# Graph layer with mixture of experts on one core: token turning moved ahead of the up product, two smaller moves in the DMA queues

## What was changed

Three things move. (1) In each round of the expert stage, `turn_x`, `high_x` and `low_x` of tile n+3 become the first work of TensorE, ScalarE and VectorE. (2) The pool weights are loaded by SyncE's queue behind the first chunk of x, no longer by ScalarE's, and the wait for the pool bias moves from TensorE to VectorE. (3) Of the very last group's maxima, the last part is stored as three columns and then one, each when it is ready.

```diff
@@ SyncE, first stage
                     load(xs[:, a:b, 0:D], x_v[:, a:b, :], s_x[c])
+                    if c == 0:
+                        load(w_nat, Wp.rearrange("(c p) k -> p c k", p=P), s_wp)
@@ SyncE, edge stage
                         for part in range(PARTS):
+                            if g == GROUPS - 1 and part == PARTS - 1:
+                                sp.wait_ge(s_fold, g * G + G + G - 1)
+                                sp.dma_start(run_v[:, COLS - STEPS:COLS - 1, :], run[:, k, G - STEPS:G - 1, :])\
+                                  .then_inc(s_rst[k], 16)
...
-                            sp.dma_start(run_v[:, bass.ds(g * G + part * STEPS, STEPS), :],
-                                         run[:, k, part * STEPS:(part + 1) * STEPS, :]).then_inc(s_rst[k], 16)
+                            first, steps = part * STEPS, STEPS
+                            if g == GROUPS - 1 and part == PARTS - 1:
+                                first, steps = G - 1, 1
+                            sp.dma_start(run_v[:, bass.ds(g * G + first, steps), :],
+                                         run[:, k, first:first + steps, :]).then_inc(s_rst[k], 16)
@@ ScalarE, first stage
-                act.dma_start(w_nat, Wp.rearrange("(c p) k -> p c k", p=P)).then_inc(s_wp, 16)
-                act.dma_start(bp_b[:, :], bp.partition_broadcast(P)).then_inc(s_wp, 16)
+                act.dma_start(bp_b[:, :], bp.partition_broadcast(P)).then_inc(s_x[1], 16)
@@ VectorE, first stage
-                    dve.wait_ge(s_x[c], 16 if c < 4 else 32)
+                    dve.wait_ge(s_x[c], 32 if c in (1, 4) else 16)
...
-                dve.wait_ge(s_wp, 32)
@@ TensorE, first stage
-                pe.wait_ge(s_wp, 32)
+                pe.wait_ge(s_wp, 16)
@@ ScalarE, expert stage
                     n = it * RING + u
+                    if more_x:
+                        high_x(n + X_AHEAD, u + X_AHEAD)
                     if more_h:
                         turned = it * 2 + (u + H_AHEAD) // 2
                         gelu(n + H_AHEAD, 0)
                         high_h(n + H_AHEAD, u, 0, e[u + H_AHEAD], turned)
                         gelu(n + H_AHEAD, 1)
-                    if more_x:
-                        high_x(n + X_AHEAD, u + X_AHEAD)
-                    if more_h:
                         high_h(n + H_AHEAD, u, 1, e[u + H_AHEAD], turned)
                     weigh(it, u, e[u])
@@ VectorE, expert stage
                     n = it * RING + u
+                    if more_x:
+                        low_x(n + X_AHEAD, u + X_AHEAD)
                     if more_h:
                         bias_h(n + H_AHEAD, u % 2, e[u + H_AHEAD])
                         low_h(n + H_AHEAD, u % 2, 0, e[u + H_AHEAD])
-                    if more_x:
-                        low_x(n + X_AHEAD, u + X_AHEAD)
-                    if more_h:
                         low_h(n + H_AHEAD, u % 2, 1, e[u + H_AHEAD])
                     bias_y(n, u, e[u])
@@ TensorE, expert stage
                     n = it * RING + u
+                    if more_x:
+                        turn_x(n + X_AHEAD, u + X_AHEAD, it + (u + X_AHEAD) // RING)
                     if more_h:
                         up(n + H_AHEAD, u % 2, e[u + H_AHEAD])
-                    if more_x:
-                        turn_x(n + X_AHEAD, u + X_AHEAD, it + (u + X_AHEAD) // RING)
                     down(it, u, e[u])
```

More of the change, by code:

```diff
@@ L534, in _ @@
                 for k in range(2):
-                    sp.wait_ge(s_rst[k], 16 * PARTS * (GROUPS // 2))
+                    sp.wait_ge(s_rst[k], 16 * (PARTS * (GROUPS // 2) + k))
                 sp.wait_ge(s_w2s, 16 * NEXP)
@@ L656, in _ @@
                 for k in range(2):
-                    pool.wait_ge(s_rst[k], 16 * PARTS * (GROUPS // 2))
+                    pool.wait_ge(s_rst[k], 16 * (PARTS * (GROUPS // 2) + k))
                 pool.wait_ge(s_ep, 1)
```

## What the kernel has to compute

```python
def gnn(feat, weight, src, dst, W_pool, b_pool, W_self, b_self, W_neigh, b_neigh):
    h = relu(feat @ W_pool.T + b_pool)                       # 3125 x 256
    m = h[src] * weight                                      # 53125 edges
    neigh = segment_max(m, dst)                              # 0 where a node has no edge
    return feat @ W_self.T + b_self + neigh @ W_neigh.T + b_neigh

def ffn(x, Wg, bg, W1, b1, W2, b2):                          # 8 experts, 256 -> 1024 -> 256
    top_w, top_i = top_k(x @ Wg + bg, 2)
    w_dense = sum(one_hot(top_i) * softmax(top_w)[..., None], axis=1)
    for e in range(8):
        h = gelu(x @ W1[e] + b1[e])                          # erf form
        out = out + w_dense[:, e:e + 1] * (h @ W2[e] + b2[e])
    return out

x = x + gnn(layernorm(x), ...)
x = x + ffn(layernorm(x), ...)
```

## Baseline

| | us |
|---|---|
| time, median of 3 runs | 1032.56 |
| lowest and highest run | 1030.52, 1035.5 |
| the profiled execution's own time | 1033.42 |
| its span in the trace | 1031.7 |

### Profiler output for the unedited kernel

How to read it: one execution, slowest core, us unless ns; L and a number is a source line. 1 busy time by engine, 2 the same in 40 slices (tenths; PEclk the granted TensorE clock), 3 DMA queues, 4 the chain that set the end, 5 groups by cost and what they waited for, 6 DMA issues and landing times. The chain is left out here.

```text
span 1031.7 us, 16756 instructions
## 1 busy us (share of the span) xinstructions
PE 699.0 (68%) x3651; PEld 446.9 (43%) x3652; DVE 694.3 (67%) x1694; ACT 491.4 (48%) x1061; POOL 629.1 (61%) x585
## 2 busy tenths in 40 slices
PE   3934544545545676676764676189999999999994
PEld 2622222223223343343332565146666666666663
DVE  4756877888788898676665456756666666666662
ACT  2523544544554555454444133445555555555552
POOL 6777777777777777777776441135544555445532
PEclk9965555555555555555555698589999999999998
DMA  7887788888988988776766499368877778878663
GB/s 247 266 297 247 266 275 286 296 293 270 325 291 252 331 307 286 224 251 218 238 221 213 116 396 306 96 138 129 131 122 124 128 130 134 127 124 132 115 101 44
DMA packets 203020, 219.03 MB, mean 212 GB/s; under 512 B 136259, under 2 KB 166426, under 8 KB 200662
## 3 DMA queue, kind: packets, MB, share of 16 engines
q1 hardware_dynamic: 168644, 144.42, 47.0%
q0 software_dynamic: 32272, 71.54, 28.4%
q10 hardware_dynamic: 2050, 2.49, 0.7%
HBM read 105.82 MB, written 85.09 MB: 185 GB/s over the span
## 5 line engine op out<-in xcount | busy, mean ns | idle before, releaser
L642 POOL DMA_INDIRECT arena<-h_rows,arena x379 | 385.8, 1018 | 117.2 <-issue 81.1
L1046 DVE SCALAR_TENSOR_TENSOR arena<-arena,ps 128x256 f32<-128x256 f32 x416 | 197.1, 474 | 120.8 <-ACT ps L780 114.2
L780 ACT ACTIVATE ps<-arena 128x256 f32<-128x256 f32 x416 | 187.5, 472 | 184.7 <-DMA arena<-h_rows,arena 144.3
L1488 POOL DMA_INDIRECT xs<-ffn_in,q_tok x56 | 81.9, 1462 | 159.6 <-DVE xs L1608 73.9
L1681 PE MATMUL ps<-arena,xs 128*128 x672 | 157.7, 385 | 29.5 <-DVE xs L1608 29.4
L1619 DVE SCALAR_TENSOR_TENSOR xs<-ps,k,arena 128x512 f32<-128x512 f32 x112 | 83.9, 751 | 76.8 <-PE ps L1681 76.7
L1496 POOL DMA_INDIRECT out_dram<-xs,q_tok x56 | 88.4, 1579 | 54.0 <-ACT xs L1572 50.1
L1625 DVE SCALAR_TENSOR_TENSOR xs<-xs,sh 128x512 f16<-128x512 f32 x112 | 84.2, 751 | 51.3 <-ACT xs L1564 45.1
L1681 PEld LDWEIGHTS ps<-arena,xs 128*128 128x128 f16 x672 | 66.1, 99 | 109.3 <-issue 48.6
L1556 ACT ACTIVATE xs<-xs 128x512 f32<-128x512 f32 x112 | 69.6, 621 | 60.3 <-DVE xs L1619 60.3
L1564 ACT ACTIVATE xs<-xs,sh 128x512 f16<-128x512 f32 x112 | 80.2, 716 | 21.2 <-ACT xs L1556 21.0
(11 more groups left out here) (263 smaller groups left out, 1163.6 us busy)
## 6 DMA issues: line engine op xcount, KB each, us to landing
running_max<-arena SPq DMA_DIRECT2D x104, 512.0 KB
arena<-in_L_ffn_W_dram SPq DMA_DIRECT2D x16, 1024.0 KB, 6.5
w_parts<-arena SPq DMA_DIRECT2D x8, 1024.0 KB, 11.1
arena<-h_rows,arena POOLq DMA_INDIRECT x379, 4.2
arena<-w_parts SPq DMA_DIRECT2D x5, 1024.0 KB, 8.8
arena<-in_L_ffn_b_dram SPq DMA_DIRECT2D x8, 512.0 KB, 7.4
early_columns<-arena SPq DMA_DIRECT2D x4, 896.0 KB, 5.1
h_rows<-arena SPq DMA_DIRECT2D x25, 128.0 KB, 4.0
```

Source lines behind the costliest of these rows:

```text
L642: pool.indirect_dma_start(gath[:, s, :], None, h_dram, bass.IndirectOffsetOnAxis(index, 0), bounds_check=last_h, oob_is_err=False)\
L780: act.activation(scaled(g, s), gath[:, s, :], ACT.Copy, scale=col(w_e, g * G + s)).then_inc(s_scaled, 1)
L1046: dve.scalar_tensor_tensor(out=run[:, k, s, :], in0=before, scalar=col(flag, g * G + s), in1=scaled(g, s), op0=ALU.add, op1=ALU.max).then_ ...
L1488: pool.indirect_dma_start(tg[:, n % RING, :], None, x2_dram, bass.IndirectOffsetOnAxis(q_tok[:, n:n + 1], 0), bounds_check=last_tok, oob_i ...
```

## Forecast, written ahead of the run

It took a loop through the ordered lists of ScalarE and VectorE, 6.83 us a round, to bound the changed kernel, with TensorE waiting. Sum: 1032.6 + 36 - 4 = 1065 us, range 1050 to 1077.

## Timing with the edit

Slower: a run takes 3.4% more time than it did.

| | before | after |
|---|---|---|
| median, us | 1031.54 (4 runs) | 1066.35 (4 runs) |
| lowest to highest | 1028.84 to 1035.50 | 1065.22 to 1067.27 |
| profiled execution's own time, span | 1033.42, 1031.7 | 1067.27, 1065.5 |
| first bias_y, last bias_y in the span | 689.5, 1019.0 | 687.2, 1052.9 |

The ratio is 1.0335, 95% interval 1.0311 to 1.0359: the change costs 3.4%. (The median of before had another run added since the prediction.

A forecast was written before the change was run, and what follows sets the result against it.

The forecast's parts named there:

- Bound before: the loop, not an engine: Expert stage before: a loop from up product through gelus and low_x back sets the 6.16 us round; TensorE busy about 5.5.
- The new loop: Expert stage: ScalarE's and VectorE's in-order lists close a loop from bias_y through low_x, bias_h and low_h back, 6.83 us.
- the 0.14 added by judgement: Expert stage, second gelu to second low_h: without high_x in the gap, 1.53 us should become about 0.1 to 0.2 longer.
- The cost of the rounds: Expert stage: each round 0.67 us longer than before, over 54 rounds a cost of 36 us.
- The pool weights: First stage: weights arrive some 3 to 4 us sooner, cutting ScalarE's 7.07 us idle; 3 us credited.
- The split last store: End of the edge stage: splitting the store shortens one transfer, saving about 1 us.
- The other side: Expert stage: TensorE's 5.5 us sets the round, saving up to 32 us: 997 us, 1015 if half; chance of faster 0.12.

## Review

### Why the prediction was right

**The main cause.** The slowdown of 3.4% is a new wait in the expert stage: VectorE takes low_x (the low fp16 part of the tokens three tiles ahead) first in a round, and low_x waits for ScalarE's high_x, which is behind the weighting of the tile just finished. The two biases of the next tile, whose product is ready, queue behind it. That closes a loop through both ordered lists of 6.85 us, where the old loop through the up product took 6.11; the stage grew by 36.2 us. It is shown from both sides. With the order of the expert rounds alone changed the kernel took 1068.6 us against 1031.3. With the changed kernel's low_x moved behind the two biases on VectorE, and nothing else, it took 992.0.

The Trainium skill, page "TensorE: Matmul & The Clock Gate", section "Architectural detail: the array is 16× 32×32, not 1× 128×128", states that the queues of ScalarE and VectorE are strictly first in, first out. The trace agrees: VectorE stood 50.7 us in 41 rounds before the copy of low_x, and the two biases started back to back right behind it.

**Bound before: the loop, not an engine.** Right. Before, low_x released the up product and TensorE idled about half a microsecond a round (23.4 us in 46 rounds). With the two small parts in and the tokens turned earlier on TensorE, but ScalarE and VectorE in their old order, the kernel took 1030.3 us, as with the two small parts alone (1030.4). The prediction read the clock from the page as nine tenths; the digit 9 there is 90% or more, and the granted clock in this stretch is 1.00.

**The new loop, put together from durations of the old trace: 6.83 us.** The loop is the right one, and it measured 6.85, but the nearness is in part luck. By the means of 40 rounds after (700 to 980), with the prediction's term behind each: first bias to second gelu 2.43 (2.39), on to the second low_h 1.52 (1.67), on to weigh 1.45 (1.37), weigh to high_x 0.48 (0.51), high_x to the next bias 0.97 (0.89). The first three terms were read start to start from the same pairs in the old trace, so waits and issue time were inside; they held to within 0.08, but for the 0.14 added by judgement to the second. That step missed: without high_x between them the second high_h began 0.76 us after the gelu, before it was 0.78. The last two were durations of the operations themselves, since those pairs did not stand side by side before. The 0.14 made up for what the other joints lacked.

**The cost of the rounds, 0.67 us x 54 = 36 us.** The total is right, 36.2 us, but by two small errors against each other. The old round was read from two marks of one round as 6.16 us; over 46 rounds it is 6.11, and the difference 0.74. But it does not hold for all 54 rounds that were charged. From bias_y to bias_y, 48 rounds in the middle cost 35.34 us, the first three 1.24 together, and the last four, in which the pipeline runs empty, gave 0.38 back.

**The pool weights, 3 us.** They were turned 4.3 us sooner (8.20 against 12.48 us), and the last store of h rows was issued 3.7 us sooner (51.9 against 55.6). In the changed kernel the last maximum of the edge stage started 2.2 us sooner than before (564.6 against 566.8), but this cannot be put down to the weights: in the kernel with the new expert order alone, where they are turned at 12.30 us, it started at 564.2. First bias_y of the six kernels profiled stood anywhere between 686.2 and 690.3 us. So it is not shown that any of the 3 us reached the end.

**The split last store, about 1 us.** This step missed. From the end of the last maximum to the gather that waits for the store it went down from 3.43 us (567.30 to 570.73) to 2.51 (565.10 to 567.61), as forecast; the other kernels with the split store have 2.50 to 2.53, the one other without it 3.43. But from the same maximum to the first gather of node maxima, which starts the next stage, it is 10.42 and 10.40 us without the split and 10.33 to 10.35 with it: less than 0.1 us is left. The 0.9 us was given back, since that gather also waits for the indices at the end of a chain of small VectorE operations, which does not wait for the store (they came 2.2 us sooner, as the last maximum did: 574.5 against 576.7). The page "DMA: Bandwidth & Descriptors" of the Trainium skill, section "Anatomy of one DMA — SWDGE (gpsimd) path", gives a fixed part of about 2.0 us and 436 GB/s for a transfer issued by GpSimd. By it, 384 KB less (128 KB in place of 512) would be worth an estimated 0.9 us. This store is issued by SyncE, and its 0.92 us agrees.

With these two parts alone the kernel took 1030.4 us, ratio 0.9983 (0.9962 to 1.0004): some 1.7 us where 4 were credited, and not surely any. The forecast of 1065 us came so near to 1066.35 also because two errors worked against each other: this credit was about 2.3 us too large, and the median that it was taken off was 1.1 us too high (1032.6 against 1031.5).

**The other side, TensorE as the pace, 997 us or 1015 if half came.** It did not happen, since the new loop was closed. But its price was close: with low_x behind the biases the rounds ran at 5.40 us and the kernel at 992.0. There TensorE is the pace: its trace has it busy in all of the 240 us from 700 to 940, while VectorE waited for it 39 times. The margin is small, though. The way through ScalarE and VectorE took 5.24 us in the shortest rounds, so taking work from TensorE would save at most about 0.2 us a round before that way binds again (an estimate from these two numbers).

### What to carry to other kernels

In a pipeline over engines with ordered lists, moving an operation to the front of a round puts everything behind it under its wait. Before such a move, follow each list from the moved operation back to itself and add start-to-start times along the loop; compare it with the loop that was cut and with the work of the busiest engine. Place an operation that waits for another engine behind those whose data is already there, even where its result is wanted early: here that order was worth 74 us (1066.4 to 992.0).

### What the hardware showed beyond expectation

The busy time of TensorE's matmuls is not its work. Per round it was 5.60 us before (256.61 / 45.8) and 5.60 after (228.85 / 40.9), for the same instructions at the same granted clock 1.00; yet with low_x behind the biases a whole round took 5.40, with TensorE busy throughout and its clock 1.00 as well. Where one matmul group follows another without a wait, the next starts before the recorded end of the last: the turn of 0.38 us at 804.12 ends at 804.50, and the up product starts at 804.34. In a round with a wait this 0.16 us stands in the busy time once more, which is most of the difference. So an engine that is shown busy for 5.60 of 6.11 us could do the round in 5.40. The limit read from busy time was too high by 0.2 us a round, about 11 us over 54 rounds. With low_x behind the biases 1005 us was expected at the least, and 992.0 measured; this is most of that gap.
